# Marking the asked nodes with one-hot products, and turning part of each adjacency chunk on TensorE

### Which function is being tuned?

```python
def gcn_conv(x, W, b, src, dst, n):
    h = x @ W
    loops = jnp.arange(n, dtype=src.dtype)
    s = jnp.concatenate([src, loops])
    d = jnp.concatenate([dst, loops])
    deg = segment_sum(ones, d, num_segments=n)
    dis = where(deg > 0, rsqrt(maximum(deg, 1e-12)), 0.0)
    norm = dis[s] * dis[d]
    return segment_sum(h[s] * norm[:, None], d, num_segments=n) + b

user_vec = user_emb[user_idx]
g = relu(gcn_conv(service_emb, W1, b1, src, dst, NUM_SERVICES))
g = gcn_conv(g, W2, b2, src, dst, NUM_SERVICES)
ctx = g[context_idx].reshape(context_idx.shape[0], -1)
y = concatenate([user_vec, ctx], axis=1) @ fc_W + fc_b
```

### What does the change do?

Before, the asked nodes were marked by twelve tables in DRAM, written, scattered into and read back. Now ScalarE makes a one-hot of each asked node's low and high part, TensorE sums the products of these over twelve columns, and VectorE derives the table from the sum. The gathers of degrees move behind the build. In the build, a DMA transposes 21 of the 25 words of a chunk; TensorE turns the last four in a PSUM bank, ScalarE copies them back over the words in the adjacency slot, and a plain DMA takes them to the turned rows. That bank is one of the six that were filled in turn, so five remain.

```diff
-BANKS = 6
+BANKS = 5
+PE_WORDS = 4
+DMA_WORDS = CW - PE_WORDS
-def pair_behind(g, dd):
-    return pairs_before(g) + -(-CPOS * (dd + 1) // PAIR)
+def pair_behind(g, dd, words=CW):
+    return pairs_before(g) + -(-(CPOS * dd + 2 * words) // PAIR)
...
+        words_bf, words_u16 = (pp[2][:, BANK:BANK + PE_WORDS * P // 2].bitcast(dt) for dt in (BF16, U16))
...
+        def late_words(g, dd):
+            return slice(dd * ROW_WORDS + DMA_WORDS * P, (dd + 1) * ROW_WORDS)
...
@@ SyncE
-            sp.wait_ge(asked_clear, 1)
-            for table_k in asked_tables:
-                sp.dma_start(table_k.rearrange("(l h) o -> l (h o)", h=NH), asked[:]).then_inc(asked_zero, 16)
-            sp.wait_ge(asked_out, 16 * BB * CTX)
-            for k, table_k in enumerate(asked_tables):
-                sp.dma_start(asked_all[:, k * NH:(k + 1) * NH], table_k.rearrange("(l h) o -> l (h o)", h=NH)).then_inc(asked_in, 16)
...
-                    sp.wait_ge(evicted, pair_behind(g, dd))
+                    sp.wait_ge(evicted, pair_behind(g, dd, DMA_WORDS))
                     if used:
                         sp.wait_ge(rows_out[k], 16 * used)
-                    sp.dma_start_transpose(turned_rows[k], adj16[g % SLOTS][:, dd * ROW_WORDS:(dd + 1) * ROW_WORDS]).then_inc(rows_turned[k], 16)
+                    sp.dma_start_transpose(turned_rows[k][:, 0:DMA_WORDS, :], adj16[g % SLOTS][:, dd * ROW_WORDS:dd * ROW_WORDS + DMA_WORDS * P]).then_inc(rows_turned[k], 16)
+                    sp.wait_ge(words_back, fetched_before(g) + dd + 1)
+                    sp.dma_start(turned_flat[k][:, DMA_WORDS * P:], adj16[g % SLOTS][:, late_words(g, dd)]).then_inc(rows_turned[k], 16)
@@ GpSimd
-            pool.wait_ge(asked_zero, 16 * BB * CTX)
-            for k in range(BB * CTX):
-                nc.gpsimd.indirect_dma_start(asked_tables[k], bass.IndirectOffsetOnAxis(ap=place_i[:, k:k + 1], axis=0),
-                    ccl[:, k:k + 1], None).then_inc(asked_out, 16)
-            pool.wait_ge(dis_out, 16)
-            for k in range(BB * CTX):
-                nc.gpsimd.indirect_dma_start(ctx_dis[:, k:k + 1], None, dis_table,
-                    bass.IndirectOffsetOnAxis(ap=place_i[:, k:k + 1], axis=0)).then_inc(ctx_dis_in, 16)
-            pool.wait_ge(asked_set, 1)
...
-                        pool.wait_ge(rows_turned[k], 16 * (used + 1))
+                        if n == 0:
+                            pool.wait_ge(asked_set, 1)
+                        pool.wait_ge(rows_turned[k], 32 * (used + 1))
...
                     if b == 0:
+                        pool.wait_ge(dis_out, 16)
+                        for k in range(BB * CTX):
+                            nc.gpsimd.indirect_dma_start(ctx_dis[:, k:k + 1], None, dis_table,
+                                bass.IndirectOffsetOnAxis(ap=place_i[:, k:k + 1], axis=0)).then_inc(ctx_dis_in, 16)
                         pool.wait_ge(y_done, NG)
@@ ScalarE
+            def ask(places):
+                for k in places:
+                    lo, hi = asked_far[2 * (k % 2)], asked_far[2 * (k % 2) + 1][:, 0:NH]
+                    nc.scalar.activation(lo, iota_lo[:], ACT.Square, bias=neg_lo[:, k:k + 1])
+                    nc.scalar.activation(hi, iota_lo[:, 0:NH], ACT.Square, bias=neg_hi[:, k:k + 1]).then_inc(hot_parted, 1)
+                    parted[0] += 1
+                    act.wait_ge(hot_parted, parted[0])
+                    nc.scalar.activation(asked_lo[:, k, :], lo, ACT.Relu, bias=one[:, 0:1], scale=-1.0)
+                    ins = nc.scalar.activation(asked_hi[:, k, :], hi, ACT.Relu, bias=one[:, 0:1], scale=-1.0)
+                ins.then_inc(asked_hot, 1)
...
                     nc.scalar.copy(sums_s[:, BB * ROWS:NS * ROWS], pp[2][:, 0:(NS - BB) * ROWS]).then_inc(sums_set, 1)
+                    ask(range(0, BB * CTX // 2))
                     act.wait_ge(root_in, 1)
                     nc.scalar.activation(dis[:], tmp49[:], ACT.Sqrt).then_inc(root_out, 1)
+                    ask(range(BB * CTX // 2, BB * CTX))
...
                     nc.scalar.mul(adj16[g % SLOTS][:, m0 * P:m1 * P], bank(gp)[:, 0:(m1 - m0) * P], PAIR_SCALE).then_inc(evicted, 1)
+                    for gw in range(max(g - 1, 0), min(g + 1, TURNED_G)):
+                        for dd in range(chunks_of(gw)):
+                            if pair_behind(gw, dd) + LAG == gp:
+                                act.wait_ge(words_turned, fetched_before(gw) + dd + 1)
+                                nc.scalar.copy(adj16[gw % SLOTS][:, late_words(gw, dd)], words_u16).then_inc(words_back, 1)
@@ VectorE
-                    dve.wait_ge(asked_in, 16 * BB * CTX)
-                    V.tensor_reduce(asked[:].rearrange("p (h o) -> p h o", o=1), asked_all.rearrange("p (k h) -> p h k", k=BB * CTX), axis=AX.X, op=ALU.min).then_inc(asked_set, 1)
...
+            def set_asked():
+                dve.wait_ge(asked_sum, 1)
+                dve.wait_ge(nodes_set, 1)
+                link(V.tensor_scalar(asked_off, psY[:, 0:NH], 0.0, float(FAR), ALU.is_equal, ALU.mult))
+                V.tensor_tensor(asked[:], asked_off, nodes[:], ALU.add).then_inc(asked_set, 1)
             less_part(2)
             flag_neighbours()
+            set_asked()
@@ TensorE
             walk(skip, on_turn)
+            pe.wait_ge(asked_hot, 2)
+            for k in range(BB * CTX):
+                MM(psY[:, 0:NH], asked_lo[:, k, :], asked_hi[:, k, :], start=(k == 0), stop=False)
+            MM(psY[:, 0:NH], ident16[0:1, :], all_blocks[0:1, :], start=False, stop=True).then_inc(asked_sum, 1)
...
             def aggregate(g, k):
...
+                for dd in range(c):
+                    if g < TURNED_G and pair_behind(g, dd) == pairs_before(g) + k + 1:
+                        turn_words(g, dd)
                 return ins
+            def turn_words(g, dd):
+                if fetched_before(g) + dd:
+                    pe.wait_ge(words_back, fetched_before(g) + dd)
+                for i in range(PE_WORDS):
+                    o = dd * ROW_WORDS + (DMA_WORDS + i) * P
+                    ins = nc.tensor.transpose(words_bf[:, i * P:(i + 1) * P], adj_words[g % SLOTS][:, o:o + P], ident16[:])
+                ins.then_inc(words_turned, 1)
```

More of the change, by code:

```diff
@@ L244, in gcn_kernel @@
     dis_table = nc.dram_tensor("dis_table", (NP, 1), F32).ap()
-    asked_tables = [nc.dram_tensor(f"asked_table{k}", (NP, 1), I32).ap() for k in range(BB * CTX)]
     kept_table = nc.dram_tensor("kept_table", (sum(SIZES[TURNED_G:]) * P, D), F32).ap()
@@ L330, in gcn_kernel @@
         place_hi = sb("place_hi", [P, BB * CTX], I32)
+        neg_lo, neg_hi = (sb(name, [P, BB * CTX], F32) for name in ("neg_lo", "neg_hi"))
+        nodes = sb("nodes", [P, NH], F32)
+        one = sb("one", [P, 1], F32)
+        all_blocks = sb("all_blocks", [1, NH], BF16)
         row_place, kept_place = (sb(name, [P, BB * CTX], I32) for name in ("row_place", "kept_place"))
@@ L348, in gcn_kernel @@
         adj16 = [at(o, SLOT_BYTES, U16) for o in adj_at]
+        adj_words = [at(o, SLOT_BYTES, BF16) for o in adj_at]
         src32 = [at(h * OH_HALF, OH_SIDE, I32).rearrange("p (n k i) -> p i k n", k=4, i=8) for h in range(2)]
@@ L456, in gcn_kernel @@
         assert 2 * CTX * ROW_BYTES <= SLOTS * SLOT_BYTES and CTX <= TURN_RING
-        asked_all = sums_s[:, 0:BB * CTX * NH].bitcast(I32)
+        asked_lo = at(0, BB * CTX * P * 2, BF16).rearrange("p (k j) -> p k j", j=P)
+        asked_hi = at(BB * CTX * P * 2, BB * CTX * NH * 2, BF16).rearrange("p (k h) -> p k h", h=NH)
+        asked_far = [at(BB * CTX * (P + NH) * 2 + 64 + k * P * 4, P * 4, F32) for k in range(4)]
+        asked_off = feat[:, 0, 0:NH]
+        assert BB * CTX * (P + NH) * 2 + 64 + 4 * P * 4 <= 4 * TB
         b_rows = at(E0, BANK * 4, F32)
@@ L470, in gcn_kernel @@
         ps = [pp[k // 2][:, k % 2 * BANK:(k % 2 + 1) * BANK] for k in range(4)]
-        bank = lambda n: pp[n % BANKS // 2][:, n % 2 * BANK:(n % 2 + 1) * BANK]
+        bank = lambda n: pp[n % BANKS // 2][:, n % BANKS % 2 * BANK:(n % BANKS % 2 + 1) * BANK]
+        words_bf, words_u16 = (pp[2][:, BANK:BANK + PE_WORDS * P // 2].bitcast(dt) for dt in (BF16, U16))
         fill_banks = [pp[2][:, BANK:2 * BANK], psX[:, :]]
@@ L498, in gcn_kernel @@
         rows_out = [sem(f"rows_out{k}") for k in range(TURN_RING)]
-        asked_far, asked_clear, asked_zero, asked_out, asked_in, placed = map(sem, ("asked_far", "asked_clear", "asked_zero", "asked_out", "asked_in", "placed"))
+        asked_hot, asked_sum, nodes_set, placed, hot_parted = map(sem, ("asked_hot", "asked_sum", "nodes_set", "placed", "hot_parted"))
         dis_out, ctx_dis_in, own_out, asked_set, kept_done, kept_read, kept_zero = map(sem, ("dis_out", "ctx_dis_in", "own_out", "asked_set", "kept_done", "kept_read", "kept_zero"))
@@ L502, in gcn_kernel @@
         got = [sem(f"got{k}") for k in range(2 * CTX)]
+        words_turned, words_back = map(sem, ("words_turned", "words_back"))
```

(43 more changed lines are left out.)

### Where does the old version spend its time?

The page is one execution under the profiler, slowest core; times in us unless marked ns, Lnnn a source line. Parts: engine busy times, 40 slices in busy tenths (PEclk is TensorE's granted clock), DMA queues, the critical chain, the costliest instruction groups (busy, mean ns, idle before and its releaser), DMA issues.

```text
span 780.3 us, 19835 instructions
## 1 busy us (share of the span) xinstructions
PE 564.4 (72%) x8336; PEld 523.1 (67%) x8336; DVE 619.1 (79%) x1465; ACT 447.1 (57%) x795; POOL 280.8 (36%) x273
## 2 busy tenths in 40 slices
PE   0453657756536587377886988898979899987997
PEld 0353657746535587267886888898879899964663
DVE  9999999999919999969786887877778675444456
ACT  4996288988709811145674776786766774321120
POOL 1100000022400000877777776676675211176000
PEclk9967779879857885579898998999989999999999
DMA  7100000000001000117789999999999747058236
GB/s 126 17 1 1 1 1 1 2 4 2 1 0 20 1 2 2 41 46 136 140 146 166 205 195 179 188 180 206 184 172 180 146 133 176 11 214 312 109 139 249
DMA packets 168656, 78.69 MB, mean 101 GB/s; under 512 B 156556, under 2 KB 159815, under 8 KB 168563
## 3 DMA queue, kind: packets, MB, share of 16 engines
q1 hardware_dynamic: 150226, 46.84, 35.9%
q0 software_dynamic: 14000, 22.81, 11.3%
q10 hardware_dynamic: 4336, 7.74, 2.8%
HBM read 25.99 MB, written 48.51 MB: 95 GB/s over the span
## 4 chain that ended last, share of the span: by engine, by line
DVE 38%; PE 33%; DMA 16%; issue 5%; ACT 5%; POOL 2%; another core or an unknown queue 0%; SPq 0%; DVEq 0%; POOLq 0%
DVE arena L1178 12%; DVE arena L1179 12%; PE pp L1761 11%; DMA arena<-ordered_keys,window 11%; PE psY L1770 9%; PE pp L1897 4%; DVE arena L1165 3%; PE pp L1851 3%; DMA arena<-arena 2%; PE pp L1863 2%; ACT arena L882 2%; POOL arena L798 1%; ACT arena L938 1%; DMA out_dram<-arena 1%; PE pp L1696 1%
## 5 line engine op out<-in xcount | busy, mean ns | idle before, releaser
L1761 PE MATMUL pp<-arena 128*128 128x128 fp8e5 (+1 forms) x2401 | 195.5, 226 | 7.5 <-DVE arena L1373 7.1
L966 ACT ACTIVATE arena<-pp 128x512 uint16<-128x512 f32 x308 | 170.5, 593 | 41.8 <-PE pp L1761 36.7
L1770 PE MATMUL psY<-arena 128*128 128x96 bf16 x2401 | 157.3, 212 | 36.2 <-ACT arena L966 35.9
L882 ACT ACTIVATE arena<-arena,neg_word 128x780 fp8e4<-128x780 bf16 (+1 forms) x200 | 170.2, 943 | 0.0
L798 POOL DMA_INDIRECT arena<-ordered_keys,window x147 | 151.6, 1031 | 49.7 <-issue 28.8
L1761 PEld LDWEIGHTS pp<-arena 128*128 128x128 fp8e5 (+1 forms) x2401 | 153.6, 100 | 8.2 <-issue 6.0
L1770 PEld LDWEIGHTS psY<-arena 128*128 128x128 fp8e4 x2401 | 128.9, 101 | 38.9 <-ACT arena L966 38.6
L1372 DVE TENSOR_SCALAR arena<-arena 128x380 int32<-128x380 int32 (+7 forms) x224 | 112.4, 502 | 45.6 <-PE pp L1761 45.4
L1178 DVE TENSOR_TENSOR arena<-arena 128x832 f32<-128x832 f32 (+4 forms) x121 | 107.4, 888 | 2.8
L1179 DVE TENSOR_TENSOR arena<-arena 128x832 f32<-128x832 f32 (+4 forms) x121 | 106.9, 883 | 0.0
L1676 PE MATMUL psY<-arena 128*128 128x128 fp8e4 x1024 | 74.2, 241 | 25.5 <-DVE arena L1165 20.9
(11 more groups left out here) (251 smaller groups left out, 700.1 us busy)
## 6 DMA issues: line engine op xcount, KB each, us to landing
out_dram<-arena SPq DMA_DIRECT2D x12, 512.0 KB, 2.8
out_dram<-arena ACTq DMA_DIRECT2D x12, 512.0 KB, 2.9
arena<-ordered_keys,window POOLq DMA_INDIRECT x147, 2.8
arena<-in_L_rec_fc_W_dram SPq DMA_DIRECT2D x7, 294.0 KB, 5.1
arena<-in_L_rec_edge_index_dram SPq DMA_DIRECT2D x2, 384.0 KB
arena<-in_L_rec_edge_index_dram ACTq DMA_DIRECT2D x2, 384.0 KB
arena<-n_L_rec_service_emb_dram SPq DMA_DIRECT2D x1, 768.0 KB
arena<-in_L_rec_fc_W_dram SPq DMA_DIRECT2D x7, 98.0 KB, 5.2
```

Of the source, the lines that this page charges most:

```text
L882: ins = nc.scalar.activation(cols8[n % BUFS][:, 4 * u:4 * u + 4, 0:c1 - c0], high4[:, :, c0:c1], ACT.Sign, bias=neg_word[:, u:u + 1], satu ...
L966: nc.scalar.mul(adj16[g % SLOTS][:, m0 * P:m1 * P], bank(gp)[:, 0:(m1 - m0) * P], PAIR_SCALE).then_inc(evicted, 1)
L1761: ins = MM(bank(gp)[:, m * P:(m + 1) * P], src_hot(h, n, b % 2), dst_hot(h, n, b % 2), start=b % 2 == 0, stop=b % 2 == 1 or b == NH - 1)
L1770: ins = MM(psY[:, dd * D3:(dd + 1) * D3], adj_tile(g % SLOTS, p), features(0, b), start=(p == 0), stop=(dd == c - 1 and b == NH - 1))
```

### How long did it take before?

| | before |
|---|---|
| median of 3 runs | 788.34 us |
| profiled execution, its own time | 782.11 us |
| profiled execution, span | 780.3 us |
| granted TensorE clock, mean | 0.863 |
| PE busy | 564.4 us (72%) |
| DVE busy | 619.1 us (79%) |
| ACT busy | 447.1 us (57%) |
| POOL busy | 280.8 us (36%) |
| chain that ended last | DVE 38%, PE 33%, DMA 16%, issue 5%, ACT 5%, POOL 2% |
| gathers of degrees, L766, 12 of them | 18.4 us of POOL |

### Faster or slower?

The kernel now needs 3.2% less time.

The changed kernel takes 759.01 us (median of 10 runs, 753.07 to 764.08), the kernel before beside it 789.04 us (777.39 to 795.28). The ratio is 0.9684, with a 95% interval of 0.9631 to 0.9737: about 25 us faster, and 30 us by the two medians.

What follows compares the result with a forecast made beforehand. The build of adjacency rows was taken as the larger place, its transposing queue 95.9% busy, with TensorE also holding up periods. 788 - 25 + 10 - 1.5 - 1.6 gave about 770; 773 us was said for small added marking work, range 754 to 791.

Steps and rivals of the forecast that it cites:

- The gathers of degrees: Before the first key gather: twelve gathers leave the path, saving 1.6 us, and go into a 23.6 us idle wait of GpSimd.
- the DMAs of the old marking were hidden: Marking of asked nodes: its DMAs cost no time, and most of the replacement on ScalarE is hidden too.
- The relief of the DMA: Build of adjacency rows: transposes fall from 6.0 to 5.1 us; shorter gathers and stalls save 25 us over some 25 chunks.
- the way that was forecast: Build: transposes share engines with key gathers, and waits for gathers hold back evictions and so TensorE.
- The price of turning: Build: TensorE turns four words a chunk, 0.24 us a chunk, adding 10 us over 41 chunks.
- The early wait for a transpose: Chain of waits: an early wait of 8.5 us for a transpose should lose 1 to 2 us.
- The rival: Build: plain copy blocks the next transpose, period stays, TensorE works 10 us more; near 800 us, slower by over 2%: 0.12.
- Five banks: Build: they cost nothing, as products following three pairs behind stop TensorE before the banks do.

### Why the range held and the reasons for it did not

**The time.** 773 us was forecast, with 754 to 791, and 759.01 us was measured. The direction was right and the range held, but the sum put the gain in the wrong place: it gave 15 us to the turned words, which are worth about 8, and next to nothing to the marking, which is worth about 18. That the total came within 14 us is luck, since one term that was too large stood in for one that was left out.

**The main cause was missed.** The step that failed is the sentence that the DMAs of the old marking were hidden: the forecast gave the marking and the gathers of degrees together 1.6 us. They are worth about 17.7 us of the 25. With the new marking alone, and the words turned by DMA as before, the kernel took 765.5 us against 784.6 us (ratio 0.9775). With the twelve old scatters of 128 4-byte words into DRAM put back, unread and unwaited for, it took 782.6 us (ratio 1.0003). With six of them it took 765.2 us, and with twelve gathers of the same size in their place 766.0 us (ratios 0.9812 and 0.9800). So a burst of about 1,500 one-word writes to DRAM stopped TensorE in the middle of a block of 85 products in which it waited for no other engine, and with it ScalarE and VectorE. In the trace of the kernel before, TensorE stands for 16.6 us, ScalarE for 16.1 and VectorE for 14.3 us; with the scatters put back, TensorE's gaps sum to 17.3 us. This stop is called the hold below. The last scatter was issued by 207 us, and the first read that waits for them started at 234 us in the kernel before. The gathers of degrees, which are as many single words but reads, landed in 3.6 us (median).

**The sign of it stood in the profile.** On the chain of waits the old marking itself appears only as 1.1 us of VectorE. What the burst did was booked under "issue". These are two pieces of the chain of the kernel before, 195 to 285 us:

```profile
213.37 16.05 issue
...
230.65 3.33 another core or an unknown queue
```

A piece of 16 us that waits for nothing the profile knows of, where the pieces around it are work of known instructions, is a question that a forecast has to answer; here it was the larger part of the gain. The other piece, whose cause the profile does not know either, ends at 234.0 us, when the last scatter completes.

**The writes do pile up.** Every scatter signals its completion to a semaphore, and the traces record a part of these signals (sixteen to a DMA; recorded are 92 to 99 of 192 for the three kernels with twelve scatters below, 77 of 96 with six, and all 192 for the gathers). The times are us from the start of each trace, and "issued" is the start of the last issue:

| | last one issued | longest stretch without a signal | last signal | TensorE goes on |
|---|---|---|---|---|
| kernel before, 12 scatters | 205.2 | 208.8 to 226.7 | 234.1 | 227.0 |
| turned words alone, 12 scatters | 205.1 | 210.5 to 227.7 | 233.9 | 227.3 |
| new marking alone, 12 scatters put back | 205.3 | 219.7 to 229.7 | 233.8 | 229.8 |
| the same with 6 scatters | 196.3 | 208.6 to 211.1 | 213.8 | 210.9 |
| the same with 12 gathers | 206.3 | 194.4 to 196.3 | 211.1 | not held |

The last of twelve scatters is followed by signals for 29 us, the last of twelve gathers for 5 us. Where TensorE is held, the signals stop as well, for 10 to 18 us, and both go on within 0.5 us of each other. Writes that are still under way are not enough for a hold: with six scatters signals came until 213.8 us, and TensorE went through its block from 207.1 to 213.2 us meanwhile with a gap of 0.28 us.

**What ties TensorE to the writes is not shown.** No packet is recorded in the hold and no semaphore is waited for. One thing in the trace sits near the right place: the only instruction load near, one packet of 16 KB, is at about 211 us, where TensorE stops. The Trainium skill, in "Runtime: NRT & Kernel Launch", section "Instruction fetch mechanics", says that each sequencer drives its own DMA queue to fetch the next page of code, and that the cost of this is mostly hidden. If a page was held behind the backlog of writes, the hold is a late code page. The record does not support this: the packet took 1.3 us and had ended by 211.5 us (0.9 us with the new marking alone), the next one is at 235.9 us, and TensorE went on at 227.0 us, between the two. With the scatters put back TensorE also stopped three times within the block, after 55, 72 and 73 products by the trace's records. No run here moved the page against the burst, so the cause behind the writes stays open. The Trainium skill, in "DMA: Bandwidth & Descriptors", table "Specifications", says that transfers under 512 bytes are done as read-modify-write. Here twelve scatters of 4-byte words did harm and twelve gathers of the same size did not; how the writes are carried out no run shows.

**The relief of the DMA was oversized.** The forecast counted 25 us for shorter gathers and stalls. The shorter transpose with the plain copy but without the turning gave a ratio of 0.9864, about 11 us. The forecast had a chunk fall from 6.0 to 5.1 us on the transposing queue. Counted in the same way it went from 5.9 to 5.7 us (440 to 600 us), and the queue stayed 95.7% busy. The plain copies now add to this queue. And its share is no measure of work: the shares of all queues in this stretch add up to 1.19 of the 16 engines in both kernels, so the recorded times of packets overlap. SyncE's transpose instructions do take less, 4.48 us in place of 4.94 us in the median. What the build gained is in the waits over its whole length (346.3 to 653.0 us before, 330.6 to 631.0 us after). Before:

```profile
ACT arena L938 <- DMA arena<-ordered_keys,window: 54.3, 17, 5.6
...
PE psY L1770 <- ACT arena L966: 35.9, 12, 5.1
```

After:

```profile
ACT arena L961 <- DMA arena<-ordered_keys,window: 46.1, 19, 6.2
...
PE psY L1814 <- ACT arena L989: 29.1, 16, 5.5
```

ScalarE waits 8.2 us less for key gathers, TensorE 6.8 us less for ScalarE, and the build is 6.3 us shorter. Not all of this belongs to the words. Three kernels that leave every word to the DMA and are not held in the sort (the new marking alone, and with six scatters or twelve gathers added) have a build of 303.0 to 304.0 us, so about 3 us of the 6.3 are the words', by one trace each. The five kernels with all words by DMA have 48.8 to 58.6 us of ScalarE waiting for gathers and 33.1 to 36.0 us of TensorE waiting for ScalarE, the changed kernel 46.1 and 29.1 us. This fits the way that was forecast, from transposes to gathers to evictions, at less than half its size, and does not prove it.

**The price of turning is not resolved.** The forecast took 10 us off for it. The turns are 164 transposes in groups of four, 0.39 us a group by the timeline of the changed kernel, so 16 us of TensorE's busy time. Yet its busy time in the build rose by only 1.5 us, 264.95 to 266.47 us, while the granted clock there rose from 0.93 to 0.96 (0.93 to 0.94 in all five kernels with every word by DMA). So a larger part of the build ran at 2.4 GHz rather than 1.2, and that fits a busy time that hardly grew. What raised the clock, the turns themselves or shorter stalls, no run separates. Leaving the turns out won 2.7 us, which is within the noise. ScalarE's copy takes 0.58 us a chunk where about 0.5 was forecast, its busy time in the build rose by 17 us (210.60 to 227.60 us), and the build got shorter all the same.

**The early wait for a transpose.** The forecast had a wait of 8.5 us on the chain lose 1 to 2 us. The waits do not answer one to one: two in the build before, 17.2 us together, and three after, 13.3 us together. That is 4 us less, of which the forecast's term is a part.

**The gathers of degrees** did leave the path: the first key gather now starts 3.7 us after the write of the last sorted keys and not 5.5 us (312.2 to 316.0 us, 326.8 to 332.3 us), 1.8 us as against 1.6 forecast. With the old scatters put back, this move was in the kernel as well and the time was that of before, so it is not seen in the time: the keys were written 1 us later there (327.8 us). They were as late with the turned words alone (327.7 us), which has the old marking, so the new marking work is not the reason; the hold itself differs by a us or so from trace to trace.

**The rival did not come.** It had the plain copy block the next transpose and the stage keep its period, near 800 us. In the timeline of the changed kernel a transpose is being issued until 462.2 us, its copy goes out at 462.25 us and the next transpose at 462.9 us, so there the copy holds up nothing, and the build got shorter.

**Five banks** were expected to cost nothing. No run isolated them; the kernel with the turned words alone, which has five banks, is 8 us faster than before.

### What carries over to other kernels?

Don't mark or count through bursts of one-word writes to DRAM, even when nobody waits for them: half as many (768) were harmless here, and 1,536 within 18 us held three engines for 14 to 17 us. When a burst of DMAs is called hidden, look at when it completes and not only at when it was issued. In a chain of waits, treat a long piece without a cause as a term of the forecast, and look at what was issued in the 30 us ahead of it. A queue that shows 96% busy need not give back time in proportion to the work taken off it; here 16% fewer transposed words gave 2 to 4% a chunk. Read what the next engine waits for.

### What did the runs show that was not expected?

A burst of twelve scatters of 128 4-byte words stops TensorE in a block in which it waits for no other engine, although no semaphore ties the two: 17.3 us of gaps with twelve, 0.3 us with six, none with twelve gathers. In the hold, 217 to 230 us, the granted clock is 0.50, that is 1.2 GHz, after TensorE had stopped at 210.4 us; it was 0.90 from 205 to 217 us.

The completion signals of the scatters stop with TensorE and go on with it, 17.9 us later in the kernel before.

The price is not proportional to the number of scatters: six cost nothing that the times show (765.2 us against 765.5 us without any), twelve cost 17 us. Where between them it sets in was not tried, and neither was twelve at a slower pace.

Leaving 16% of the words untransposed, and sending them through the same queue as plain copies, changed the share it shows by 0.2 points.
